# Edge-pair counts and the node update of a graph layer in one stage

**Profiler page.** The page is one execution under the profiler, slowest core; times in us unless marked ns, Lnnn a source line. Parts: engine busy times, 40 slices in busy tenths (PEclk is TensorE's granted clock), DMA queues, the critical chain, the costliest instruction groups (busy, mean ns, idle before and its releaser), DMA issues. The chain is left out here.

```text
span 4120.4 us, 51550 instructions
## 1 busy us (share of the span) xinstructions
PE 3371.7 (82%) x15980; PEld 2252.9 (55%) x15981; DVE 1991.7 (48%) x3774; ACT 1218.6 (30%) x1541; POOL 1113.7 (27%) x956
## 2 busy tenths in 40 slices
PE   5689999999989565730799989999889988999754
PEld 2244444444458333420578767787568866787422
DVE  2146555555557252555346534555346634455412
ACT  1156656655520131213123211332113311232210
POOL 0177777776400213441100011001100011000122
PEclk9889999999998776865899989999999999999867
DMA  2244443443200103433100100001000010000034
GB/s 80 68 127 122 113 113 104 114 111 102 79 0 0 53 21 109 131 98 123 34 25 25 58 29 0 36 26 49 26 19 25 19 48 26 28 28 32 21 102 155
DMA packets 164313, 255.06 MB, mean 62 GB/s; under 512 B 71656, under 2 KB 85258, under 8 KB 164205
## 3 DMA queue, kind: packets, MB, share of 16 engines
q0 software_dynamic: 90880, 106.08, 9.6%
q1 hardware_dynamic: 55307, 124.78, 9.0%
q10 hardware_dynamic: 18018, 22.83, 2.1%
HBM read 204.33 MB, written 48.87 MB: 61 GB/s over the span
## 5 line engine op out<-in xcount | busy, mean ns | idle before, releaser
L500 PE MATMUL p_B<-w,hid 128*125 128x512 f32 x1280 | 568.6, 597 | 5.4 <-DVE pre L562 5.4
L1721 ACT ACTIVATE b_area<-b_area,b_neg 125x1250 f32<-125x1250 f32 x160 | 214.1, 1338 | 661.5 <-DVE b_neg L2015 661.5
L500 PEld LDWEIGHTS p_B<-w,hid 128*125 128x125 f32 x1280 | 237.6, 188 | 307.4 <-issue 302.1
L1876 PE MATMUL b_bank<-self_in,b_probT 125*125 125x128 f32 x3200 | 376.2, 273 | 2.4 <-DVE b_area L2048 2.4
L1876 PEld LDWEIGHTS b_bank<-self_in,b_probT 125*125 125x125 f32 x3200 | 364.9, 188 | 20.5 <-issue 20.5
L443 POOL DMA_INDIRECT at_src<-ends_rows,idx_src x160 | 311.8, 1949 | 193.7 <-PE p_A L517 152.9
L2012 DVE CUSTOM_DVE_ANT_0 b_area<-b_bank,b_area 125x1250 f32<-125x1250 f32 x160 | 233.6, 1460 | 237.9 <-PE b_bank L1845 210.3
L1845 PE MATMUL b_bank<-b_KT,b_q_parts 128*125 128x512 f32 (+1 forms) x1440 | 321.0, 368 | 30.7 <-DVE b_top L2012 26.4
L1659 POOL TENSOR_TENSOR b_q_parts<-agg,b_q_parts 128x500 fp32r<-128x500 f32 x40 | 46.3, 1158 | 902.7 <-ACT b_q_parts L1716 902.7
L1800 PE MATMUL b_bank<-b_zT,b_area 128*128 128x250 f32 x1280 | 280.0, 379 | 4.9 <-ACT b_zT L1680 4.9
L1845 PEld LDWEIGHTS b_bank<-b_KT,b_q_parts 128*125 128x125 f32 x1440 | 236.1, 191 | 74.3 <-DVE b_top L2012 28.4
(11 more groups left out here) (319 smaller groups left out, 5402.5 us busy)
## 6 DMA issues: line engine op xcount, KB each, us to landing
b_area<-log_counts SPq DMA_DIRECT2D x40, 610.4 KB
f_w<-in_L_ffn_w ACTq DMA_DIRECT2D x24, 512.0 KB
f_rows<-expert_rows SPq DMA_DIRECT2D x27, 392.0 KB
expert_results<-f_result SPq DMA_DIRECT2D x27, 392.0 KB
attr<-in_attr_T ACTq DMA_DIRECT2D x78, 125.0 KB, 5.6
expert_rows<-no_rows SPq DMA_DIRECT2D x40, 206.0 KB
b_m_w<-in_L_gnn_m_w SPq DMA_DIRECT2D x8, 1024.0 KB
log_counts<-log_pairs SPq DMA_DIRECT2D x10, 610.4 KB
```

The source lines that it names most:

```text
L500: mm = pe.matmul(pB[:, j % BANKS, :], hid[:, 1 - u, k, j * P:(j + 1) * P], w2[:, k, :], start=(k == 0), stop=(k == KC - 1))
L1721: act.activation(prob[:, h % 2, :], prob[:, h % 2, :], ACT.Exp, bias=neg[:, h % 2, :], accum_out=den[:, h % 2, :]).then_inc(s_P, 1)
L1876: mm = pe.matmul(att_sum[:, h * DH:(h + 1) * DH], probT[:, h % 2, t, :], V[:, t * D + h * DH:t * D + (h + 1) * DH], start=(t == 0), stop=( ...
```

**Starting point.**

| stretch, us from the start | what | TensorE busy | VectorE busy | ScalarE busy | granted TensorE clock |
|---|---|---|---|---|---|
| 1180 to 1228 | end of the messages, count tile 0 | 42.06 | 35.81 | 0.00 | 0.83 |
| 1228 to 1357 | count tiles 1 to 9 | 116.69 | 97.51 | 13.38 | 0.88 |
| 1357 to 1400 | start of the node update | 2.82 | 1.36 | 2.41 | 0.50 |
| 1400 to 1440 | its first part | 37.52 | 10.91 | 7.07 | 0.99 |
| 1440 to 1475 | activation, start of the second part | 16.72 | 11.77 | 18.34 | 0.71 |

**Reference program.**

```python
# first layer: after messages have been summed by dst into agg
u = mish(jnp.concatenate([x, agg], axis=-1) @ W3 + b3)
out = u @ W4 + b4
y = x + out
mu = jnp.mean(y, axis=-1, keepdims=True)
var = jnp.mean(jnp.square(y - mu), axis=-1, keepdims=True)
return (y - mu) * jax.lax.rsqrt(var + LN_EPS) * gamma + beta

# third layer, attention over the edges
scores = jnp.einsum('ehd,ehd->eh', q[src], k[dst])
smax = jax.ops.segment_max(scores, src, num_segments=N)
ex = jnp.exp(scores - smax[src])
denom = jax.ops.segment_sum(ex, src, num_segments=N)
attn = ex / denom[src]
out = jax.ops.segment_sum(attn[:, :, None] * v[dst], src, num_segments=N)
```

**Change tried.** Counts and node update become one stage with one block. In each round of the update a count tile comes first: tiles 0 to 4 in the first part, tile 5 between the parts (behind the activation), tiles 6 to 9 ahead of the first four rounds of the second part. On TensorE and VectorE a tile's counts stand before the transposes and products of the round, and before its copies and additions, in program order. There is one set of three count banks in place of two, and ScalarE evacuates them with `keep_counts`. The loads are issued at the start of the joint stage, and TensorE waits for them ahead of its products, not ahead of the first transpose.

```diff
-def pair_counts(nc, core, a, keep):
...
-def node_update(nc, core, a, keep):
+def pairs_and_update(nc, core, a, keep):
...
+        hot16, src16 = sb("hot_dst16", [P, GT, P], BF16), sb("hot_src16", [P, GT, NODES], BF16)
+        zeros = sb("zeros16", [1, 512], BF16)
+        counts = core.ps("p_pairs", [P, 3, 512], F32, ctx)
+        s_hot, s_seg, s_tile, s_read, s_zero = (sem("pairs_" + n) for n in ("hot", "seg", "tile", "read", "zero"))
         block = ctx.enter_context(nc.Block())
         HALF = NT // 2 * D
 
-        def pairs(eng, *stages, base=0):
-
-            with eng.Fori(0, NT // 2) as i:
+        HIDDEN_BEHIND = NT // 2
+
+        def rounds(eng, first, last, *stages, base=0, tile=None):
+
+            with eng.Fori(first, last) as i:
+                if tile:
+                    tile(i + base // 2 + base // NT)
                 for stage in stages:
                     for u in range(2):
                         stage(2 * i + u, u, 2 * i + u + base)
+
+        def both_parts(eng, one, two, between, tile=None):
+
+            rounds(eng, 0, NT // 2, *one, tile=tile)
+            between()
+            rounds(eng, 0, NT // 2 - 1, *two, base=NT, tile=tile)
+            rounds(eng, NT // 2 - 1, NT // 2, *two, base=NT)
+
+        def visits(eng, n, body):
+
+            first = eng.value_load(keep.ranges[0:1, bass.ds(n, 1)], min_val=0, max_val=NG - 1)
+            last = eng.value_load(keep.ranges[0:1, bass.ds(n + NT, 1)], min_val=1, max_val=NG)
+            seen = eng.value_load(keep.ranges[0:1, bass.ds(n + 2 * NT, 1)], min_val=0, max_val=NG * (NT + 1))
+            with eng.Fori(first, last) as g:
+                body(g, g + seen)
 
         @block.sync
         def _(sp):
             for s in (s_T, s_curT, s_U, s_pre, s_stats, s_mv, s_var, s_y, s_cur):
                 sp.sem_inc(s, LEAD)
+            sp.sem_inc(s_seg, GT * NG + GT)
+            sp.sem_inc(s_hot, 2 * GT * NG)
+            sp.sem_inc(s_read, 1)
             sp.dma_start(keep.x[:, :].rearrange("p (t d) -> p t d", d=D), a["x"].rearrange("(t p) d -> p t d", p=P)).then_inc(w_in, 16)
             sp.dma_start(w3[:, :, :], weight_rows(a["L0_gnn_W3"][D:2 * D, :])).then_inc(w_in, 16)
             sp.dma_start(w4[:, :, :], weight_rows(a["L0_gnn_W4"])).then_inc(w_in, 16)
@@ -733,8 +669,8 @@
                 pool.wait_ge(s_var, LEAD + t + 1)
                 pool.tensor_tensor(rstd[:, u, :], var_eps[:, u, :], keep.minus_half[:, :], ALU.pow).then_inc(s_rstd, 1)
 
-            pairs(pool, biases)
-            pairs(pool, power)
+            rounds(pool, 0, NT // 2, biases)
+            rounds(pool, 0, NT // 2, power)
 
         @block.scalar
         def _(act):
@@ -744,33 +680,70 @@
                     act.activation(cur[:, u, :], rows[:, at(t, D)], ACT.Copy).then_inc(s_cur, 1)
                 return stage
 
-            pairs(act, take(keep.agg[0:P, :]))
-            act.wait_ge(s_pi, 1)
-            for h in range(2):
-                act.wait_ge(s_pre, LEAD + NT // 2 * (h + 1))
-                act.wait_ge(s_T, LEAD + NT)
-                part = slice(h * HALF, (h + 1) * HALF)
-                act.activation(keep.agg[0:P, part], keep.self_in[:, part], ACT.Sigmoid, scale=-1.0).then_inc(s_sig, 1)
-            for h in range(2):
-                act.wait_ge(s_sig, h + 1)
-                part = keep.agg[0:P, h * HALF:(h + 1) * HALF]
-                act.activation(part, part, ACT.Arctan).then_inc(s_atan, 1)
-            for h in range(2):
-                act.wait_ge(s_atan, h + 1)
-                part = keep.agg[0:P, h * HALF:(h + 1) * HALF]
-                act.activation(part, part, ACT.Sin, scale=-2.0, bias=half_pi[:, :]).then_inc(s_cos, 1)
-            act.wait_ge(s_mish, 2)
-
             def evacuate(t, u, c):
                 act.wait_ge(s_T, LEAD + c + 1)
                 act.wait_ge(s_U, LEAD + c - 1)
                 act.activation(curT[:, u, :, :].rearrange("p k m -> p (k m)"), pT[:, u, 0:KC * P], ACT.Copy).then_inc(s_curT, 1)
 
-            pairs(act, take(keep.self_in), evacuate, base=NT)
+            def keep_counts(n):
+                act.wait_ge(s_tile, n + 1)
+                for b, tiles in ((0, 4), (1, 4), (2, 2)):
+                    copy = act.activation(keep.log_pairs[:, 4 * b:4 * b + tiles, at(n, P)],
+                                          counts[:, b, 0:tiles * P].rearrange("p (s d) -> p s d", d=P), ACT.Copy)
+                copy.then_inc(s_read, 1)
+
+            def mish():
+                act.wait_ge(s_pi, 1)
+                for h in range(2):
+                    act.wait_ge(s_pre, LEAD + NT // 2 * (h + 1))
+                    act.wait_ge(s_T, LEAD + NT)
+                    part = slice(h * HALF, (h + 1) * HALF)
+                    act.activation(keep.agg[0:P, part], keep.self_in[:, part], ACT.Sigmoid, scale=-1.0).then_inc(s_sig, 1)
+                for h in range(2):
+                    act.wait_ge(s_sig, h + 1)
+                    part = keep.agg[0:P, h * HALF:(h + 1) * HALF]
+                    act.activation(part, part, ACT.Arctan).then_inc(s_atan, 1)
+                for h in range(2):
+                    act.wait_ge(s_atan, h + 1)
+                    part = keep.agg[0:P, h * HALF:(h + 1) * HALF]
+                    act.activation(part, part, ACT.Sin, scale=-2.0, bias=half_pi[:, :]).then_inc(s_cos, 1)
+                act.wait_ge(s_mish, 2)
+                keep_counts(HIDDEN_BEHIND)
+
+            with act.Fori(0, NT // 2) as i:
+                for u in range(2):
+                    take(keep.agg[0:P, :])(2 * i + u, u, 2 * i + u)
+                keep_counts(i)
+            mish()
+            for first, last, more in ((0, NT // 2 - 1, True), (NT // 2 - 1, NT // 2, False)):
+                with act.Fori(first, last) as i:
+                    for stage in (take(keep.self_in), evacuate):
+                        for u in range(2):
+                            stage(2 * i + u, u, 2 * i + u + NT)
+                    if more:
+                        keep_counts(i + HIDDEN_BEHIND + 1)
 
         @block.tensor
         def _(pe):
-            pe.wait_ge(w_in, 96)
+            pe.wait_ge(s_zero, 1)
+
+            def tile_counts(n):
+                pe.wait_ge(s_read, n + 1)
+                for b in range(3):
+                    pe.matmul(counts[:, b, :], zeros[0:1, 0:P], zeros[0:1, :], start=True, stop=False, skip_group_check=True)
+
+                def body(g, v):
+                    for j in range(GT):
+                        pe.wait_ge(s_hot, 2 * (GT * v + j + 1))
+                        for s in range(NT):
+                            mm = pe.matmul(counts[:, s // 4, (s % 4) * P:(s % 4 + 1) * P], src16[:, j, s * P:(s + 1) * P],
+                                           hot16[:, j, :], start=False, stop=False, skip_group_check=True)
+                        mm.then_inc(s_seg, 1)
+
+                visits(pe, n, body)
+                for b in range(3):
+                    mm = pe.matmul(counts[:, b, :], zeros[0:1, 0:P], zeros[0:1, :], start=False, stop=True, skip_group_check=True)
+                mm.then_inc(s_tile, 1)
 
             def transposes(t, u, c):
                 pe.wait_ge(s_cur, LEAD + c + 1)
@@ -781,6 +754,7 @@
 
             def product(w):
                 def stage(t, u, c):
+                    pe.wait_ge(w_in, 96)
                     pe.wait_ge(s_curT, LEAD + c + 1)
                     pe.wait_ge(s_pre, LEAD + c - 1)
                     for k in range(KC):
@@ -788,8 +762,7 @@
                     mm.then_inc(s_U, 1)
                 return stage
 
-            pairs(pe, transposes, product(w3))
-            pairs(pe, transposes, product(w4), base=NT)
+            both_parts(pe, (transposes, product(w3)), (transposes, product(w4)), lambda: tile_counts(HIDDEN_BEHIND), tile_counts)
 
         @block.vector
         def _(dve):
@@ -803,13 +776,27 @@
                 mine = keep.self_in[:, at(t, D)]
                 dve.tensor_tensor(mine, pU[:, u, :], mine, ALU.add).then_inc(s_pre, 1)
 
-            pairs(dve, evacuate, add_self)
-            for h in range(2):
-                part = slice(h * HALF, (h + 1) * HALF)
-                dve.wait_ge(s_cos, h + 1)
-                dve.tensor_tensor(keep.self_in[:, part], keep.self_in[:, part], keep.agg[0:P, part], ALU.mult).then_inc(s_mish, 1)
-            dve.wait_ge(w_in, 96)
-            dve.wait_ge(s_bias, 2 * NT)
+            def one_hots(n):
+                def body(g, v):
+                    for j in range(GT):
+                        dve.wait_ge(s_seg, GT * v + j + 1)
+                        dve.tensor_scalar(hot16[:, j, :], keep.node_id[:, at(n, P)], keep.dst_f[:, bass.ds(GT * g + j, 1)], None,
+                                          ALU.is_equal).then_inc(s_hot, 1)
+                        dve.tensor_scalar(src16[:, j, :], keep.node_id16[:, :], keep.src_f[:, bass.ds(GT * g + j, 1)], None,
+                                          ALU.is_equal).then_inc(s_hot, 1)
+
+                visits(dve, n, body)
+
```

(15 more changed lines are left out.)

**Outcome.** Faster: a run takes 0.64% less time than it did.

The changed kernel took 4098.59 us (median of six executions, 4080.72 to 4101.84), the kernel before 4121.67 us in six executions: ratio 0.9936, 95% interval 0.9916 to 0.9956, about 23 us. The profiled execution took 4096.04 us; its span is 4094.5 us, 25.9 us shorter than that of before.

The account below looks back on a forecast made before the run. Stages run one after another, so the stretch from first count tile to end of node update counts, its end set by waits as much as work; -42 - 2 - 11 + 9 + 18 = -28 us gives 4094 us, range 4080 to 4110.

Parts of the forecast that it names:

- the sum: Stretch of counts and node update: -42 - 2 - 11 + 9 + 18 = -28 us.
- The loads: Before the update: issued behind count tile 0, they take away all or nearly all of TensorE's 42.3 us wait.
- The stage border: Between counts and update: joining the stages saves some 2 us.
- Tile 5 behind the activation: Between the update's two parts: the tile fills about 11 us of TensorE's 18.0 us wait.
- The hand-overs: VectorE ends a round before the next one-hots: adds 9 us at five first-part borders, 18 us at three second-part borders.
- One set of banks costs little: Count banks: one set costs little, as an evacuation of 1.34 us falls into the update.
- The rival of slower clocks: Update: pauses leave TensorE at half clock, ten rounds at +7 us, about 4164 us; slower by over 0.2%: 0.04.

**Why the prediction was right, and what in it was not.**

The forecast was 4094 us with a range of 4080 to 4110; the measured 4098.59 us lies in it. The main cause of the gain is that the update's six loads now run behind the longest count tile: TensorE's wait of 42.3 us for them is gone. The main limit on it is VectorE, which was held up by GpSimd's additions in count tile 1 and had to end a round before it could make the next tile's one-hots.

That the number came out so near is in part luck. The forecast was a sum for the stretch of counts and update, -28 us; the stretch fell by only 14.9 us (323.1 to 308.2 us, one profile each). The rest of the gain, 11.0 us between the two profiled spans, lies in stages that the change doesn't touch and that the sum didn't have. With the 14.9 us alone the kernel would have come to about 4107 us, still in the range.

- **The loads: right.** Forecast was that nearly all of the 42.3 us goes. It went: tile 0 ended at 1229.83 us, the loads had landed by 1230.67 us, when GpSimd, which waits for them, started, and the first product followed at 1231.31 us. Tile 0 was 0.8 us too short for them and the transposes filled that, so nothing was to spare. A kernel that had only the early loads, with all ten counts ahead of the update, shortened the stretch by 19.8 us: the 42.3 us less 23.8 us by which the ten tiles grew when they follow each other with one set of count banks, as nearly as that adds up.
- **The stage border: counted twice.** The forecast added 2 us for it. TensorE's wait of 42.3 us ran from the last closing matmul of the counts at 1354.86 us to the first transpose at 1397.15 us, so the border lay inside it.
- **Tile 5 behind the activation: right.** Forecast was to fill 11 of the 18.0 us that TensorE stood for the activation. The tile's matmuls ran from 1361.11 to 1372.30 us in that pause; after its close TensorE stood 5.1 us for the evacuation, which ScalarE does behind the activation, and 1.0 us more before tile 6 began at 1380.72 us. So about 12 us were filled.
- **The hand-overs: right in kind and about right in size.** Forecast were 9 us in five borders of the first part and 18 us in three of the second, where VectorE must end a round before the next tile's one-hots. Between two tiles TensorE had stood about 1.1 us before (10.2 us at nine borders). Now it stood 15.5 us at the five borders of the first part, about 10 us more, and 8.4 us at each border of the second, 25.1 us for the three, about 22 us more. With tiles 6 to 9 taken out of the second part and put between the parts, the stretch fell by 14.2 us.
- **One set of banks costs little: right only in this order.** Between two tiles lies a round of the update that hides the evacuation. Where tiles follow directly, a border took 4.0 us from the last closing matmul to the next count (1229.86 to 1233.90 us), against 1.9 us before (1229.52 to 1231.40 us).
- **What failed: the sum left out GpSimd.** Its 20 additions of bias rows start when the loads land. Before, that was in the first part of the update; now about half of them are beside the one-hots of count tile 1. Beside an addition a `src` one-hot took 1.56 us instead of 0.53 us and a `dst` one-hot 1.28 us instead of 0.27 us. With the additions alone moved to behind each round's transposes, tile 1 fell from 34.8 to 23.4 us and the stretch by 13.8 us. The two engines did not lose alike: VectorE lost 2.0 us on such a pair of one-hots, GpSimd 0.24 us on the two additions beside it (2.69 us from 1244.38 to 1247.07 us, 2.45 us from 1234.34 to 1236.79 us with no one-hot beside them). The Trainium skill, "SBUF — State Buffer", section "Who interferes with whom", says that VectorE and GpSimd share one pair of ports and that in some modes of VectorE whoever issues first holds it for the whole instruction. VectorE's side of the trace agrees, as each one-hot there ended 0.1 to 0.4 us after the addition that it ran beside; the port itself and the mode of the one-hots are shown by no run here.
- **The rival of slower clocks: came in the counts, not in the update.** It said that the new pauses leave TensorE at half clock and double a round's products of 7.13 us. The products took 7.10 us in all ten rounds, at a granted clock of 1.00; before, the first round behind each of the two long pauses took 7.89 and 9.25 us, at 0.81 and 0.72. With the transposes of these two rounds the update gained 4.6 us, which the sum didn't have. Two count tiles ran slower instead: the granted clock was 0.50 in the single groups of tile 1 and 0.82 in tile 2, whose 200 matmuls took 14.44 us, against 12.31 us at 1.00 before. How much of that is the clock and how much VectorE's pace is not parted by a run.
- **The sum, with what was measured.** Loads -42.3, activation -12, borders +10 and +22, GpSimd +13 (13.8 less what is already in the border before tile 1), the update's clock -4.6: about -14, where the stretch shows -14.9 us. This is a reckoning from single profiles; that the forecast of -28 plus 13.8 gives nearly the same rests on smaller errors that cancel.
- **What came for nothing: about 6 us outside the stretch.** The four attention blocks took 1894.8 us after, 1901.0 us before, though their code is the same. In the kernel before, VectorE paused three times, 7.0 us in all, for nothing but issue before a variance at the start of the second, third and fourth block. Two traces of the kernel before had these pauses, no kernel with the joint stage had them, and 44 idle memsets put into the kernel before, about as many instructions as the change adds on VectorE ahead of the attention, removed them: attention 1894.1 us. So it doesn't take the work of the change to remove them. That they hang on where the instructions lie is the plainest reading; no other padding was tried. The Trainium skill, "Runtime: NRT & Kernel Launch", section "Instruction fetch mechanics", says that a taken branch whose target isn't in the window of fetched code costs a stall. A pause for issue of 2.3 to 2.4 us on average stands right behind the jump back of the loop over blocks in every kernel, and the one that came and went stands six instructions behind it; no run here shows a fetch.

The rest, some 5 us between the spans of the two profiled executions, is not explained by a cause. The first expert stage holds 4.5 us of it, 298.7 us before and 294.2 us after. But that stage took between 294.2 and 300.6 us in the eight traces, and 295.5 us in the second trace of the kernel before; that is no effect that can be told from chance.

With both losses taken out (additions into the rounds, tiles 6 to 9 between the parts) the stretch took 283.1 us and the kernel 4072.63 us, 0.9885 of before (0.9869 to 0.9902). The two losses alone were 13.8 and 14.2 us, together 25.1 us: they are nearly separate.

**What to carry to other kernels.**

When a load is moved earlier, look at everything that its landing releases, not only at the engine that waited longest: here GpSimd's side work started earlier too and fell beside VectorE's one-hots. Work put between the rounds of another stage is cheap behind a round that ends with a short vector step (2.9 us here) and dear behind one that ends with a long vector tail (8.4 us). And before a few microseconds are credited to a change in a long kernel, compare the length of the stages it does not touch; here 44 idle instructions alone took the kernel before from 4115.76 to 4111.92 us.

**What the runs showed of the hardware that was not expected.**

- Two engines that touch no common tile got in each other's way, one far more than the other: a `dst` one-hot of VectorE of 0.27 us took 1.28 us and a `src` one-hot of 0.53 us 1.56 us beside GpSimd's additions of 1.25 to 1.50 us. Moved beside TensorE's products, with copies and additions of VectorE from PSUM, the same additions slowed no one-hot (at most 0.55 us for `src`, 0.29 us for `dst`).
- VectorE lost 2.0 to 2.7 us at a time at the head of a loop's body for nothing but issue, and whether it did so once or twice a block changed with 44 instructions far ahead in its program: 7.3 and 7.0 us in the kernel before, 7.0 us and none with the padding.
- TensorE's granted clock was 0.50 while it worked in groups of ten matmuls with 1.36 us between them, and 0.89 in the 15.6 us behind these, where it worked without a pause.
